# Layer 1's attention rebuilt: softmax on four sequences by two head sets by 16 queries

### What does this kernel compute?

```python
def fake_quant(x, scale, zero_point):
    q = jnp.clip(round_ste(x / scale + zero_point), QMIN, QMAX)   # 0 to 255
    return (q - zero_point) * scale

qkv = lora_linear(hidden_states, w_attn, b_attn, la_attn, lb_attn)
q, k, v = jnp.split(qkv, 3, axis=2)
...
k = fake_quant(k, kv_scale, kv_zero_point)
v = fake_quant(v, kv_scale, kv_zero_point)
scores = jnp.einsum('bhqd,bhkd->bhqk', q, k) / math.sqrt(HEAD_DIM)
scores = jnp.where(causal, scores, -jnp.inf)
attn = jax.nn.softmax(scores, axis=-1)
out = jnp.einsum('bhqk,bhkd->bhqd', attn, v)
...
return lora_linear(out, w_proj, b_proj, la_proj, lb_proj)
```

### Which lines change?

Scores are computed per sequence: a unit's tile is 128 partitions (four sequences by two head sets by 16 queries, the 16th empty) by 32 blocks of 15 keys, 480 elements. The queries are laid out with the other head set's rows zero (`q1`, cleared by GpSimd), and the keys in four copies, each with three quarters of the rows zeroed (`quarter`); two copies are made on VectorE, two on ScalarE. The division by the sum writes the probabilities into blocks of 64 columns that were cleared (`blocks1`), one sequence at a time, two on VectorE and two on GpSimd; TensorE turns these blocks as before. Keys and values are kept as levels: scale and zero point go into the copies out of PSUM, the queries' scale and the last copy. The output projection is split, its first half between the second and the third unit. The dummy matmuls inside the attention are gone.

```diff
+        q1 = lay(0, 4096).rearrange("p (f s m) -> p f s m", f=DK, s=B)
+        q1_sets = lay(0, 4096).rearrange("p (f s r q) -> p f s r q", f=DK, s=B, r=2)
+        k1 = lay(4096, 7680).rearrange("p (j f t) -> p j f t", j=4, f=DK)
...
+        pT1 = lay(21760, 4096).rearrange("p (b i s r q) -> p b i s r q", b=2, i=16, s=4, r=2)
+        pT1_banks = lay(21760, 4096).rearrange("p (b n m) -> p b n m", b=2, n=4)
+        blocks1_parts = [lay(25856, 2048), cut(7680, 2048)]
+        blocks1 = [part.rearrange("p (i m) -> p i m", i=16) for part in blocks1_parts]
+        blocks1_rows = [part.rearrange("p (n k) -> p n k", k=GP) for part in blocks1_parts]
+        oT1 = cut(512, 1920).rearrange("p (f t) -> p f t", f=DK)
...
             def scores1(u):
 
+                c = u // 2
                 if u == 0:
-                    pe.wait_ge(qk1_copied, 4)
                     pe.wait_ge(lay_zeroed, 3)
-                pe.wait_ge(k1_set, u // 2 + 1)
-                if u > 0:
-                    pe.wait_ge(s1_masked, u)
-                for n in range(8):
-                    al, f, half = n // 4, n // 2 % 2, n % 2
-                    g = 4 * u + 2 * al + half
-                    for j in range(4):
-                        at = (al * 2 + f) * 2 * GRP
-                        mm = pe.matmul(ps[64 * half:64 * half + 64, j, at:at + 2 * GRP].rearrange("p (r k) -> p r k", r=2),
-                                       q1[32 * j:32 * j + 32, f, g, :],
-                                       k1[32 * j:32 * j + 32, :, f, g * GRP:(g + 1) * GRP], start=True, stop=True)
+                pe.wait_ge(qk1_copied, 4 * c + 4)
+                pe.wait_ge(k1_half, c + 1)
+                pe.wait_ge(k1_set, c + 1)
+                for g in range(4):
+                    for f in range(DK):
+                        for i in range(4):
+                            seq = (4 * u + g) * 4 + i
+                            at = (g * DK + f) * GRP
+                            mm = pe.matmul(ps[32 * i:32 * i + 32, u, at:at + GRP].rearrange("p (j k) -> p j k", j=4),
+                                           q1[:, f, seq, :], k1[:, :, f, seq * S:(seq + 1) * S], start=True, stop=True)
                 mm.then_inc(s1_done, 1)
...
                     pe.wait_ge(ot1_copied, u - 1)
                 for f in range(DK):
...
-            values1(1)
-            scores1(1)
-            pe.wait_ge(qk1_copied, 8)
-            keep_warm(pe, 12)
-            scores1(2)
-            keep_warm(pe, 14)
-            scores1(3)
-            for u in range(NU):
-                if u == 2:
-                    pe.wait_ge(s1_masked, NU)
-                    keep_warm(pe, 16, 0)
-                attend1(u)
-            for c in range(NC):
+            def project_out1(c):
                 pe.wait_ge(ot1_copied, 2 * c + 2)
+                pe.wait_ge(s1_masked, 2 * c + 2)
                 if c == 0:
-                    pe.wait_ge(s1_masked, NU)
+                    pe.wait_ge(v1_biased, 4)
...
+            project_qk1(0, range(4))
+            project_qk1(1, range(2))
+            scores1(0)
+            scores1(1)
+            values1(0)
+            project_qk1(1, range(2, 4))
+            scores1(2)
+            scores1(3)
+            values1(1)
+            attend1(0)
+            attend1(1)
+            project_out1(0)
+            attend1(2)
+            attend1(3)
+            project_out1(1)
 
             for c in range(NC):
...
+            def copy_q1(c):
+                if c == 0:
+                    act.wait_ge(lay_zeroed, 1)
+                for i in range(2):
+                    act.wait_ge(proj1_done, 4 * c + i + 3)
+                    src = bank(2 + i if c == 0 else 5 + 2 * i).rearrange("p (s q) -> p s q", q=S)
+                    for r in range(2):
+                        half = slice(64 * r, 64 * r + 64)
+                        ins = act.activation(q1_sets[half, i, 32 * c:32 * c + 32, r, 0:S], src[half], ACT.Identity,
+                                             bias=b_q[half, i:i + 1], scale=q_scale[half])
+                    ins.then_inc(qk1_copied, 1)
...
-                                       scale=parity[:, r:r + 1])
-                i.then_inc(k1_set, 1)
+                act.wait_ge(k1_step, 2 * c + 2)
+                for j in range(2, 4):
+                    ins = act.activation(k1[:, j, :, c * TC:(c + 1) * TC], kq[:, c, :, :], ACT.Copy,
+                                         scale=quarter[:, j:j + 1])
+                ins.then_inc(k1_set, 1)
...
+
+            load_table(act, ACT.Exp)
+            act.wait_ge(inv_set, 5)
+            copy_k1(0)
+            copy_q1(0)
             part_keys1(0)
-            copy_qk1(1)
-            copy_values1(0)
-            part_keys1(1)
-            load_table(act, ACT.Exp)
+            copy_k1(1)
             exps1(0)
             exps1(1)
+            copy_q1(1)
+            part_keys1(1)
+            copy_values1(0)
+            exps1(2)
+            exps1(3)
+            copy_probs1(0)
+            copy_out1(0)
+            copy_probs1(1)
+            copy_out1(1)
             copy_values1(1)
-            exps1(2)
...
-            def to_levels(x, steps, n):
-
-                for s1, s2, op0, op1 in ((inv_scale, kv_zero, ALU.mult, ALU.add), (0.0, 255.0, ALU.max, ALU.min),
-                                         (MAGIC, MAGIC, ALU.add, ALU.subtract),
-                                         (kv_zero, kv_scale, ALU.subtract, ALU.mult)):
-                    dve.tensor_scalar(x, x, s1, s2, op0, op1).then_inc(steps, 1)
-                    n += 1
-                    dve.wait_ge(steps, n)
+            def keys1(c):
+
+                part = kq[:, c, :, :]
+                dve.wait_ge(qk1_copied, 4 * c + 2)
+                dve.tensor_scalar(part, part, 255.0, MAGIC, ALU.min, ALU.add).then_inc(k1_step, 1)
+                dve.wait_ge(k1_step, 2 * c + 1)
+                dve.tensor_scalar(part, part, MAGIC, kv_zero, ALU.subtract, ALU.subtract).then_inc(k1_step, 1)
+                dve.wait_ge(k1_step, 2 * c + 2)
+                for j in range(2):
+                    ins = dve.tensor_scalar(k1[:, j, :, c * TC:(c + 1) * TC], part, quarter[:, j:j + 1], None, ALU.mult)
+                ins.then_inc(k1_half, 1)
...
-            def keys1(c):
-                dve.wait_ge(qk1_copied, 4 * c + 4)
-                to_levels(kq[:, c, :, :], k1_step, 4 * c)
...
             def mask_and_max1(u):
+                rows = sc1[:, u, :, :]
                 dve.wait_ge(s1_done, u + 1)
-                if u == 0:
-                    dve.wait_ge(lay_zeroed, 3)
-                if u == 2:
-                    dve.wait_ge(late_zeroed, 1)
-                for j in range(4):
-                    i = dve.tensor_tensor(
-                        sc1_rows[u // 2][:, u % 2, 8 * j:8 * j + 8, 0:GRP],
-                        bank(j).rearrange("p (n k) -> p n k", n=8),
-                        mask1.unsqueeze(1).broadcast_to([P, 8, GRP]), ALU.add)
-                i.then_inc(s1_masked, 1)
+                dve.tensor_tensor(rows, bank(u).rearrange("p (n k) -> p n k", k=S),
+                                  mask1.unsqueeze(1).broadcast_to([P, 2 * NH1, S]), ALU.add).then_inc(s1_masked, 1)
                 dve.wait_ge(s1_masked, u + 1)
-                dve.tensor_reduce(stat1[:, u, 0, :], rows1(u), AX.X, ALU.max).then_inc(s1_max, 1)
-                if u not in (1, 2):
-                    dve.wait_ge(s1_max, u + 1)
-                    dve.tensor_tensor(rows1(u), rows1(u), stats1(u, 0), ALU.subtract).then_inc(s1_less, 1)
+                dve.tensor_reduce(stat1[:, u, 0, :], rows, AX.X, ALU.max).then_inc(s1_max, 1)
+                dve.wait_ge(s1_max, u + 1)
+                dve.tensor_tensor(rows, rows, stats1(u, 0), ALU.subtract).then_inc(s1_less, 1)
...
+            def place_probs1(u):
+                if u < 2:
+                    dve.wait_ge((lay_zeroed, late_zeroed)[u], (3, 1)[u])
+                else:
+                    dve.wait_ge(t1_done, 4 * u - 4)
+                dve.wait_ge(rec1_done, u + 1)
+                for i in range(2):
+                    rows = slice(32 * i, 32 * i + 32)
+                    ins = dve.tensor_tensor(blocks1_rows[u % 2][rows, :, S * i:S * i + S], sc1[rows, u, :, :],
+                                            stats1(u, 2)[rows], ALU.mult)
+                ins.then_inc(prob1_set, 1)
+
+            dve.wait_ge(inv_set, 5)
+            keys1(0)
             dve.wait_ge(bv_in, 16)
-            keys1(0)
+            dve.tensor_scalar(b_v_levels, b_v, inv_scale, kv_zero, ALU.mult, ALU.add).then_inc(b_v_set, 1)
+            mask_and_max1(0)
+            mask_and_max1(1)
+            keys1(1)
+            sums1(0)
+            sums1(1)
+            place_probs1(0)
+            place_probs1(1)
+            dve.wait_ge(b_v_set, 1)
             bias_values1(0)
             values1(0)
-            keys1(1)
-            mask_and_max1(0)
+            mask_and_max1(2)
+            mask_and_max1(3)
```

(170 more changed lines are left out.)

63 lines of the change are left out of this document (27 added, 36 removed).

### Where does the old version spend its time?

One profiled execution on the slowest core, in us unless ns is written; L12 is line 12 of the kernel. 1 busy time (PEld: TensorE's weight loads), 2 busy tenths in 40 slices (PEclk: granted clock), 3 DMA queues, 4 the chain that ended last, 5 costly groups with the idle time before them and its releaser, 6 DMA issues.

```text
span 627.6 us, 13726 instructions
## 1 busy us (share of the span) xinstructions
PE 577.8 (92%) x5498; PEld 373.4 (59%) x5499; DVE 323.4 (52%) x520; ACT 229.3 (37%) x360; POOL 100.3 (16%) x79
## 2 busy tenths in 40 slices
PE   9998999999999998978999999999998985489887
PEld 6755665656566565676455555555566754476674
DVE  1345454434645444454444334443435689963696
ACT  0243343343334333410244433443321262465435
POOL 0011121111112111002112221222130004422102
PEclk9999999999999999959999999999998997599899
DMA  8104143150414310021111000010018000000001
GB/s 340 49 1 177 36 159 113 79 192 17 177 33 159 112 80 17 15 64 46 64 35 33 33 25 25 33 34 29 18 44 245 1 2 1 2 1 2 0 1 63
DMA packets 11468, 40.12 MB, mean 64 GB/s; under 512 B 2090, under 2 KB 5858, under 8 KB 10162
## 3 DMA queue, kind: packets, MB, share of 16 engines
q1 hardware_dynamic: 9617, 34.76, 15.7%
q0 software_dynamic: 1824, 4.98, 2.4%
HBM read 35.28 MB, written 4.46 MB: 63 GB/s over the span
## 4 chain that ended last, share of the span: by engine, by line
PE 77%; DVE 9%; issue 7%; ACT 3%; DMA 2%; POOL 1%; DVEq 0%; SPq 0%; POOLq 0%; ACTq 0%
PE ps L624 15%; PE ps L456 9%; PE ps L526 9%; PE ps L659 8%; PE ps L279 6%; PE ps L481 4%; PE ps L470 3%; PE ps L643 2%; PE ps L506 2%; PE ps L730 2%; PE ps L431 2%; PE ps L493 2%; DVE arena L1145 2%; PE ps L263 2%; PE ps L271 2%
## 5 line engine op out<-in xcount | busy, mean ns | idle before, releaser
L624 PE MATMUL ps<-experts,arena 128*64 x304 | 98.7, 469 | 1.2 <-ACT arena L953 1.2
L628 PE MATMUL ps<-arena 128*64 128x352 f32 x288 | 93.6, 469 | 0.0
L456 PE MATMUL ps<-hn,arena 128*128 128x480 f32 x192 | 83.9, 579 | 3.6 <-ACT arena L876 1.0
L279 PE MATMUL ps<-mean_w 128*128 128x128 f32 x454 | 63.7, 305 | 5.9 <-ACT experts L1076 2.9
L624 PEld LDWEIGHTS ps<-experts,arena 128*64 128x64 f32 x304 | 40.5, 138 | 43.9 <-issue 39.5
L279 PEld LDWEIGHTS ps<-mean_w 128*128 128x128 f32 x454 | 60.9, 217 | 8.4 <-issue 4.2
L1124 DVE TENSOR_TENSOR arena<-ps,arena 128x480 f32<-128x480 f32 x32 | 19.6, 652 | 88.0 <-PE ps L470 88.0
L456 PEld LDWEIGHTS ps<-hn,arena 128*128 128x128 f32 x192 | 34.5, 190 | 42.5 <-issue 32.8
L1555 POOL TENSOR_TENSOR arena<-arena,stat 128x960 f32<-128x960 f32 x16 | 28.8, 1798 | 186.5 <-DVE stat L1137 186.5
L526 PE MATMUL ps<-arena 128*128 128x480 f32 x128 | 55.7, 578 | 1.5 <-DMA arena<-w_out_dram 1.5
L659 PE MATMUL ps<-experts,arena 128*64 x228 | 53.2, 383 | 0.7 <-DVE arena L1277 0.7
(11 more groups left out here) (210 smaller groups left out, 912.7 us busy)
## 6 DMA issues: line engine op xcount, KB each, us to landing
experts<-experts_dram SPq DMA_DIRECT2D x8, 2176.0 KB, 8.8
arena<-w_qkv_dram SPq DMA_DIRECT2D x8, 512.0 KB, 3.6
arena<-w_out_dram SPq DMA_DIRECT2D x8, 256.0 KB, 2.6
arena<-ys SPq DMA_DIRECT2D x4, 480.0 KB, 6.9
experts<-w_up_dram SPq DMA_DIRECT2D x1, 1024.0 KB, 10.8
experts<-w_down_dram SPq DMA_DIRECT2D x1, 1024.0 KB, 14.1
arena<-x_patches_dram SPq DMA_DIRECT2D x2, 480.0 KB, 4.7
arena<-x_patches_dram SPq DMA_DIRECT2D x1, 960.0 KB, 7.3
```

Source lines behind the costliest of these rows:

```text
L279: pe.matmul(bank(b, P), mean_w[:, :], mean_w[:, :], start=True, stop=True)
L456: mm = pe.matmul(bank(banks[n]), w_qkv[:, k, col:col + P], hn[:, k, c * GC:(c + 1) * GC, 0:GRP], start=(k == 0), stop=(k == DK - 1))
L624: mm = pe.matmul(ps[0:HALF, j, 0:FH], x_T[:, b, k, 0:HALF], experts[:, e, k * 2 * F + j * FH:k * 2 * F + (j + 1) * FH], start=(k == 0), st ...
L628: mm = pe.matmul(ps[HALF:P, j, 0:FH], x_T[:, b, k, HALF:P], up_b[:, k, j * FH:(j + 1) * FH], start=(k == 0), stop=(k == DK - 1))
```

### How fast was the old version?

| | before |
|---|---|
| median of three runs | 629.9 us |
| the profiled execution's own time | 629.37 us |
| its span | 627.6 us |
| busy: TensorE, VectorE, ScalarE, GpSimd | 577.8, 323.4, 229.3, 100.3 us |
| mean granted clock of TensorE | 0.961 |
| layer 1's attention: query and key projection begins, output projection ends | 492.0, 573.0 us |
| last exponential (L1026) ends | 554.8 us |
| VectorE's reductions of the next part's weights (L1361) end | 497.7 us |

### Did it help?

Run time went down by 3.9%.

The kernel now takes 607.13 us (median of four runs, 606.09 to 609.81) against 629.46 us of the kernel before on the same chip: a ratio of 0.961 (95% interval 0.9564 to 0.9656), 22.3 us less. The execution that was profiled is the slowest of the four: 609.81 us, with a span of 608.0 us.

What follows compares the result with a forecast made beforehand. VectorE was taken to set the pace in the middle of layer 1's attention. 520.5 + 17 + 6.7 gave 544 us against 573, 29 us saved; less 6 us for the clock, 23 saved: 607 us, 8 times in 10 between 598 and 617.

Steps and rivals of the forecast that it cites:

- The main cause: Layer 1's attention, middle: VectorE sets the pace, busy 18.22 of 18.50 us on 1,920-element tiles, three quarters masked; the change makes them 480.
- Narrow operations: Softmax on VectorE: about 0.65 us per 480-wide operation; masking, maximum and subtraction 1.9 us a unit instead of 6.7.
- The path to the last exponential: Layer 1's attention: scores begin near 501 us, the fourth exponential ends near 520.5 us instead of 555; placing adds 1.3.
- The turn of the probabilities, the products and the output projection: End of layer 1's attention: work doesn't shrink; 17 us for transposes, copies and products, 6.7 us for the projection.
- The clock: TensorE without dummy matmuls: most of the attention at low clock, 1.3 us a unit, a few us in the norm; 6 us off.
- the sum without the clock: Layer 1's attention: 520.5 + 17 + 6.7 gives an end at 544 us against 573, a saving of 29 us.
- The way to the other side: Clock low through projection, norm and up projection, GpSimd placing 3.41 us an operation: gain gone, near 634 us; slower, chance 0.02.

### Why was the prediction right, and where it was right for the wrong reason?

The forecast was 607 us (598 to 617); the kernel took 607.13 us, 22.3 us less than before.

The main cause was named rightly. Before, the softmax of layer 1's attention ran over tiles of 1,920 elements a partition of which three quarters were masked away, and VectorE, which does most of it, was busy 18.22 of 18.50 us in the middle of the attention. The change cut the tiles to 480. With the width put back, and all else of the change left in, the kernel took 632.0 us against 632.31 us of the kernel before, and the attention 81.3 us against 57.6 us of the changed kernel and 81.0 us of the kernel before. So without the narrow tiles nothing of the gain is left: 22.0 of the 23.7 us lie on the path to the last exponential, nearly all of them on VectorE, and 1.7 us behind it, where the clock happened to be low. The rest of the change, taken together, comes to about nothing once the tiles are wide; beside narrow tiles it counts for something, since two more passes of VectorE over the values, put back, made the last exponential 1.4 us later. Narrow tiles without the rest weren't tried.

Not all that VectorE was busy with before was width. Beside GpSimd's division of a wide tile two of its passes over the values took 4.51 us, and 1.42 us for the other half, where GpSimd was idle (kernel before):

```profile
504.48 1.42 DVE L1368 TENSOR_SCALAR experts<-experts 128x1024 f32<-128x1024 f32 x2
...
528.15 3.86 POOL L1602 TENSOR_TENSOR experts<-experts,arena 128x1920 f32<-128x1920 f32 x1
...
528.77 4.51 DVE L1368 TENSOR_SCALAR experts<-experts 128x1024 f32<-128x1024 f32 x2
```

The steps, one by one:

- Narrow operations. Expected: some 0.65 us for one of 480 elements, masking, maximum and subtraction 1.9 us a unit (a quarter of the sequences). Measured: 0.65 us each, 1.96 us. Right.
- The path to the last exponential. Expected 28.5 us from the start of the attention, measured 32.3 us. The terms that were too small: scores began after 10.2 us instead of 9, and placing the probabilities in blocks was put at 1.3 us a unit on VectorE and took 2.23 and 2.73 us in the first two units, 2.4 us more together. The forecast took an operation on VectorE beside one on GpSimd as if they didn't meet; with all placing on VectorE an operation took 0.65 us instead of up to 1.37 us, and the attention 57.4 us, no longer than with the work shared.
- The turn of the probabilities, the products and the output projection. Expected 23.5 us at full clock, measured 25.3 us, at full clock. What was left out: each half of the split projection waits for ScalarE's copy of the last unit ahead of it, 0.77 us of TensorE twice; before, the projection ran on without a wait. And ScalarE waited 0.60 us for the first transposes.
- The clock. This is the step that failed. The forecast took 6 us off for dropped dummy matmuls: most of the attention at the low clock, 1.3 us a unit, and a few us in the norm behind it. In the trace the clock was low only around the second half's scores and the projection of its values (0.64 from 518.4 to 527.9 us), behind a gap of TensorE, and 1.00 from there to the end of the norm, which took 13.4 us, about as before. VectorE's list hid all of it but the 0.60 us that ScalarE waited. With that gap filled by dummy matmuls, scores and projection ran at full clock, but the last exponential ended 32.3 us after the start all the same; and the attention got 1.7 us longer, because TensorE then idled 3.54 us later on and the clock was low over the first unit's turn and products. So in the runs where the low clock fell on the units it cost some 0.7 to 1.7 us, the size that the forecast put on a unit; what failed is that it would fall on most of the attention, when in the changed kernel it fell on none of the four units' turns and products. In the kernel before, the dummies cost time: without its three runs of them the attention took 77.4 us instead of 81.0 and the kernel 0.9948 of its time (0.9907 to 0.999).

So 6 us were taken off for the clock, while the attention took 5.6 us more than the sum without the clock gave (57.6 instead of 52 us), lost to placing, to a later start of the scores and to waits for copies, and at most 0.6 us of it to the clock. That the number came out nearly exact is luck: the two sizes happened to agree.

The way to the other side that was named, a clock that stays low through the norm and the up projection and narrow operations on GpSimd as long as the wide ones, did not come: the norm ran at 1.00, and a narrow GpSimd operation took 1.3 us instead of 3.4 us.

What stays open: how much the new order of the lists and the split projection are worth by themselves. They weren't tried alone. Open too is where the low clock falls in other executions: with two more passes over the values, and no dummies, it fell partly on the first unit's products (1.83 us instead of 1.05).

### What carries over to other kernels?

Where an engine with a full list works on tiles that a mask mostly empties, lay the tiles out by what survives the mask, even if the data must be spread again for TensorE: here VectorE had 5.9 us less to do a unit than with wide tiles (23.7 us over four), and the spreading took it 2.0 to 2.7 us a unit. Dummy matmuls that stand in a fixed list can hold up real work (three runs of them cost 3.6 us here), and filling one gap can push the low clock into a place that is waited for (1.7 us here). Before sharing work between VectorE and GpSimd, time the pair: two engines at half the work took as long as one at all of it.

### What did the runs show of the hardware?

An elementwise operation of VectorE on 32 partitions took as long as one on 128 of the same width (0.65 us for 480 elements). Two inputs on VectorE beside GpSimd took up to 1.37 us instead of 0.65 us. One input isn't safe from it either: a pass over the values (128x1024, a tensor with a constant) took 1.39 us beside GpSimd's placing and 0.69 us at the same place once GpSimd placed nothing. The low clock of TensorE came behind its gaps, and not always over the same work: with its first gap left, the projection of the second half's values took 5.75 us and the next eight transposes 1.04 us; with 3.7 us of dummies in that gap, 3.72 and 1.97 us. And a stage that no edit touched, layer 0's routing, moved the start of the attention by 6.4 us between kernels (492.2 to 498.6 us), which is more than most of the experiments here were after: the length of the stage, not the time of the run, told them apart.
